# Counting equal keys inside a column of edges: one comparison per batch on shifted key rows, sums shared by VectorE and ScalarE, in place of one compare-and-sum per column

## The diff under test

The key rows are stored as 16-bit floats (key minus 1562), each column's 125 keys followed by 124 fillers that equal no key. One transfer for each turn loads partition p with a shift of p + 1 elements, so that it sees first the keys of the partitions behind it, then fillers. One comparison of 17 x 124 elements replaces the masked comparisons of 17 columns; it stands at the head of the turn, before `rows_of`. DVE sums the first 9 columns of its output after `sums_of`; ACT sums the other 8, each with one instruction that accumulates. As equals behind an edge are counted now, the look-up takes the running sum that includes the column, and the rank is that sum minus 1 minus the count.

```diff
+KW = 2 * EP - 1
+LATER = EP - 1
+OTHER_KEY = 2000.0
+ON_DVE = 9
...
-        key_rows = {o: nc.dram_tensor(f"key_rows_{o}", (EC, EP), F32).ap() for o in ("src", "dst")}
+        key_rows = {o: nc.dram_tensor(f"key_rows_{o}", (EC, KW), F16).ap() for o in ("src", "dst")}
...
             for n, o in enumerate(ORDERS):
-                key_load(n, o, 0, 0, first=n == 0)
-                key_load(n, o, 1, 1, first=n == 0)
-                with sp.Fori(0, (SC_TURNS - 3) // 2) as i:
-                    key_load(n, o, i * 2 + 2, 0)
-                    key_load(n, o, i * 2 + 3, 1)
-                key_load(n, o, SC_TURNS - 1, 0)
+                for t in range(SC_TURNS):
+                    if n or t > 1:
+                        sp.wait_ge(s_rused, t + n * SC_TURNS + (1 if t == 0 else 0))
+                    later = bass.AP(key_rows[o].tensor, t * SC_U * KW + 1, [[1, EP], [1, SC_U * KW - EP]])
+                    sp.dma_start(key_row[t % 2][:, 0:SC_U * KW - EP], later).then_inc(s_key[t % 2], 16)
...
-                            sums = R_part[g][:, part, :].rearrange("p (b c) -> p b c", c=SC_U + 1)[:, :, k]
+                            sums = R_part[g][:, part, :].rearrange("p (b c) -> p b c", c=SC_U + 1)[:, :, k + 1]
...
+            def count_later(n, t, g):
+
+                act.wait_ge(s_rused, t + (n * SC_TURNS + 2))
+                for k in range(ON_DVE, SC_U):
+                    last = nc.scalar.activation(R_seen[:, k - ON_DVE, :], R_same[g][:, k, :], ACT.Copy,
+                                                accum_out=R_rank[g][:, k:k + 1])
+                last.then_inc(s_later, 1)
+
             for n in range(2):
                 rank_copy(n, 0, 0)
                 with act.Fori(0, SC_TURNS // 2) as i:
+                    count_later(n, i * 2, 0)
                     rank_copy(n, i * 2 + 1, 1)
+                    count_later(n, i * 2 + 1, 1)
                     rank_copy(n, i * 2 + 2, 0)
+                count_later(n, SC_TURNS - 1, 0)
...
-                    v.tensor_copy(R_ks[g], R_keys[o][:, bass.ds(t * SC_U, SC_U)])
+                    v.tensor_scalar(R_ks[g], R_keys[o][:, bass.ds(t * SC_U, SC_U)], -float(MIDDLE), None, ALU.add)
...
-                def ranks_of(t, g):
+                def equals_of(t, g):
 
                     dve.wait_ge(s_rhot, t + (past + 1))
                     dve.wait_ge(s_key[g], t * 8 + (16 + n * 16 * USES_OF[g]) - 8 * g)
-                    for k in range(SC_U):
-                        ins = v.scalar_tensor_tensor(R_same[:, k, :], key_row[g][:, k, :], R_ks[g][:, k:k + 1], R_tri,
-                                                     ALU.is_equal, ALU.mult, accum_out=R_rank[g][:, k:k + 1])
-                    ins.then_inc(s_rused, 1)
+                    keys = key_row[g].rearrange("p (c n) -> p c n", n=KW)[:, :, 0:LATER]
+                    v.tensor_tensor(R_same[g], keys, R_ks[g].unsqueeze(2).to_broadcast([EP, SC_U, LATER]),
+                                    ALU.is_equal).then_inc(s_rused, 1)
+
+                def ranks_of(t, g):
+
+                    dve.wait_ge(s_rused, t + (past + 2))
+                    v.tensor_reduce(R_rank[g][:, 0:ON_DVE], R_same[g][:, 0:ON_DVE, :], AX.X, ALU.add)
                     dve.wait_ge(s_rlook, t + (past + 2))
                     picked = R_prod.rearrange("p (c b) -> p c b", b=B)
...
-                    dve.wait_ge(s_rused, t + (past + 2))
+                    dve.wait_ge(s_later, t + (past + 1))
                     if o == "src":
-                        L(v.tensor_tensor(S_pos[:, bass.ds(t * SC_U, SC_U)], R_rank[g], R_look, ALU.add))
+                        L(v.scalar_tensor_tensor(S_pos[:, bass.ds(t * SC_U, SC_U)], R_look, -1.0, R_rank[g], ALU.add, ALU.subtract))
...
                     for g in range(2):
+                        equals_of(i * 2 + g, g)
                         rows_of(i * 2 + g + 1, 1 - g)
                         sums_of(i * 2 + g, g)
                         ranks_of(i * 2 + g, g)
```

More of the change, by code:

```diff
@@ L231, in gnn_program @@
         S_local = A[0:EP, 8 * EC:9 * EC]
-        key_row = [X[0:EP, n * SC_U * EP:(n + 1) * SC_U * EP].rearrange("p (c n) -> p c n", n=EP) for n in range(2)]
+        key_row = [X[0:EP, n * SC_U * EP:(n + 1) * SC_U * EP].bitcast(F16)[:, 0:SC_U * KW] for n in range(2)]
         assert 13 * EC <= B * W and 14 * EC <= (B - 1) * D and 2 * SC_U * EP <= 10 * EC
@@ L278, in gnn_program @@
         R_turn = [HY[:, R_at + 3200 + n * 1088:R_at + 3200 + (n + 1) * 1088].bitcast(BF16).rearrange("p (c n) -> p c n", n=P) for n in range(2)]
-        R_tri = HY[0:EP, R_at + 5400:R_at + 5400 + EP]
-        R_same = HY[0:EP, R_at + 7900:R_at + 9000].bitcast(BF16)[:, 0:SC_U * EP].rearrange("p (c n) -> p c n", n=EP)
+        R_same = [HY[0:EP, R_at + 7900 + n * 1060:R_at + 7900 + n * 1060 + SC_U * LATER // 2].bitcast(BF16).rearrange("p (c n) -> p c n", n=LATER)
+                  for n in range(2)]
+        R_seen = HY[0:EP, R_at + 10020:R_at + 10020 + (SC_U - ON_DVE) * LATER // 2].bitcast(BF16).rearrange("p (c n) -> p c n", n=LATER)
         R_ks = [HY[0:EP, R_at + 5600 + n * 20:R_at + 5600 + n * 20 + SC_U] for n in range(2)]
@@ L286, in gnn_program @@
         R_keys = {"src": HY[0:EP, R_at + 5800:R_at + 5800 + EC], "dst": HY[0:EP, R_at + 6300:R_at + 6300 + EC]}
-        R_rows = {o: HY[0:107, R_at + 6800 + n * 4 * EP:R_at + 6800 + (n + 1) * 4 * EP] for n, o in enumerate(("src", "dst"))}
-        assert R_at + 9000 <= 2 * B * D
+        R_rows = {o: HY[0:107, R_at + 6800 + n * 2 * KW:R_at + 6800 + (n + 1) * 2 * KW].bitcast(F16).rearrange("p (k n) -> p k n", n=KW)
+                  for n, o in enumerate(("src", "dst"))}
+        assert R_at + 10020 + (SC_U - ON_DVE) * LATER // 2 <= 2 * B * D
         V4 = A[0:EP, 9 * EC:12 * EC].rearrange("p (f c) -> p f c", f=3)
@@ L346, in gnn_program @@
         s_keyf, s_key_ps, s_keyr, s_keyst = (sem(n) for n in ("keys_ready", "keys_turned", "key_rows_ready", "key_rows_stored"))
+        s_later = sem("later_equals_counted")
         s_key = [sem(f"key_rows_loaded{k}") for k in range(2)]
@@ L434, in _ @@
                 for k, (at, w) in enumerate(KEY_CHUNKS):
-                    sp.dma_start(key_rows[o][at:at + w, :], R_rows[o][0:w, k * EP:(k + 1) * EP]).then_inc(s_keyst, 16)
+                    sp.dma_start(key_rows[o][at:at + w, :], R_rows[o][0:w, k, :]).then_inc(s_keyst, 16)
             for n in VECS:
@@ L440, in _ @@
             sp.wait_ge(s_keyst, 16 * 2 * len(KEY_CHUNKS))
[L442 to L447, removed]
-            for n, o in enumerate(ORDERS):
-                key_load(n, o, 0, 0, first=n == 0)
-                key_load(n, o, 1, 1, first=n == 0)
-                with sp.Fori(0, (SC_TURNS - 3) // 2) as i:
-                    key_load(n, o, i * 2 + 2, 0)
-                    key_load(n, o, i * 2 + 3, 1)
-                key_load(n, o, SC_TURNS - 1, 0)
+            for n, o in enumerate(ORDERS):
+                for t in range(SC_TURNS):
[3 more added lines that the diff above has]
+                    sp.dma_start(key_row[t % 2][:, 0:SC_U * KW - EP], later).then_inc(s_key[t % 2], 16)
                 if n == 0:
@@ L1040, in keys @@
                     dve.wait_ge(s_key_ps, n + 1)
-                    v.tensor_copy(R_rows[o], ps[0:107, 6 + n, 0:4 * EP]).then_inc(s_keyr, 1)
+                    v.memset(R_rows[o][:, :, EP:KW], OTHER_KEY)
+                    L(v.tensor_scalar(R_rows[o][:, :, 0:EP], ps[0:107, 6 + n, 0:4 * EP].rearrange("p (k n) -> p k n", n=EP),
+                                      -float(MIDDLE), None, ALU.add))
+                    dve.sem_inc(s_keyr, 1)
             def gate():
@@ L1093, in rank @@
                 v.memset(R_open.rearrange("p (b c) -> p b c", c=SC_U + 1)[:, :, 0:1], 0.0)
-                L(v.tensor_tensor(R_tri, before_me[0:EP, 0:EP], ident[0:EP, 0:EP], ALU.add))
-                L(v.tensor_scalar(R_tri, R_tri, -1.0, 1.0, ALU.mult, ALU.add))
                 degrees(n, o)
@@ L1138, in ranks_of @@
                     L(v.tensor_reduce(R_look, picked, AX.X, ALU.add))
-                    dve.wait_ge(s_rused, t + (past + 2))
+                    dve.wait_ge(s_later, t + (past + 1))
                     if o == "src":
-                        L(v.tensor_tensor(S_pos[:, bass.ds(t * SC_U, SC_U)], R_rank[g], R_look, ALU.add))
+                        L(v.scalar_tensor_tensor(S_pos[:, bass.ds(t * SC_U, SC_U)], R_look, -1.0, R_rank[g], ALU.add, ALU.subtract))
                         return
-                    L(v.tensor_tensor(R_a, R_rank[g], R_look, ALU.add))
+                    L(v.scalar_tensor_tensor(R_a, R_look, -1.0, R_rank[g], ALU.add, ALU.subtract))
                     L(v.tensor_copy(R_i, R_a))
@@ L1157, in rank @@
                     order.leave(SC_TURNS // 2)
+                equals_of(SC_TURNS - 1, 0)
                 sums_of(SC_TURNS - 1, 0)
```

## What the kernel has to compute

```python
x = _layernorm(x + _L0_gnn_ref(x, edge_index, ...), axis=-1)   # attention, grouped by src
x = _layernorm(x + _L1_gnn_ref(x, edge_index, ...), axis=-1)   # three convolutions, by dst
x = _layernorm(x + _L2_gnn_ref(x, edge_index, ...), axis=-1)   # three attentions, by dst
x = _layernorm(x + _L3_gnn_ref(x, edge_index, edge_type_500, ...), axis=-1)   # relations, by dst
...
out = jax.ops.segment_sum(att[:, None] * h[col], row, num_segments=n)
```

## The kernel as it stood

| what | value |
|---|---|
| median of 3 runs | 7301.03 us (7299.18 to 7302.58) |
| profiled execution, its span | 7298.6 us, 7296.7 us |
| DVE busy over the span | 5379.5 us (74%) |
| stretch 110 to 420 us (turns of dst): DVE, PE, ACT, POOL busy | 293.59, 145.57, 56.40, 246.08 us of 310 |
| stretch 520 to 830 us (turns of src): DVE, PE, ACT, POOL busy | 288.27, 153.14, 58.76, 251.55 us of 310 |
| granted TensorE clock in both stretches | 1.00 |
| chain that ended last, whole span: DVE L1130 (the column counts) | 3% |

### One profiled run, no edit

How to read it: one execution, slowest core, us unless ns; L and a number is a source line. 1 busy time by engine, 2 the same in 40 slices (tenths; PEclk the granted TensorE clock), 3 DMA queues, 4 the chain that set the end, 5 groups by cost and what they waited for, 6 DMA issues and landing times.

```text
span 7296.7 us, 102423 instructions
## 1 busy us (share of the span) xinstructions
PE 4379.0 (60%) x26058; PEld 3024.2 (41%) x26058; DVE 5379.5 (74%) x13467; ACT 985.1 (14%) x1650; POOL 4481.3 (61%) x4446
## 2 busy tenths in 40 slices
PE   3425464677577657756774567745775557735654
PEld 2425314455444334433443544434453544423333
DVE  8999997788544454454447988889888888886665
ACT  0101000222200010010002022211222012210001
POOL 3888763677177637737775357752777337737771
PEclk9999966777766566666666677877877777866677
DMA  2313276233133323323335623373334623326662
GB/s 76 87 35 93 62 182 179 84 105 105 43 105 105 94 74 105 105 52 118 105 105 105 174 79 105 105 171 95 105 105 113 170 62 105 105 60 198 207 204 51
DMA packets 406559, 791.00 MB, mean 108 GB/s; under 512 B 94123, under 2 KB 245108, under 8 KB 400244
## 3 DMA queue, kind: packets, MB, share of 16 engines
q0 software_dynamic: 203680, 521.09, 27.5%
q1 hardware_dynamic: 162494, 232.29, 10.4%
q10 hardware_dynamic: 40320, 36.86, 1.6%
HBM read 699.21 MB, written 90.24 MB: 108 GB/s over the span
## 4 chain that ended last, share of the span: by engine, by line
POOL 33%; issue 25%; DVE 25%; PE 8%; DMA 6%; DVEq 2%; ACT 1%; POOLq 0%; ACTq 0%; SPq 0%
POOL G L566 33%; DMA G<-node_table,rows 3%; DVE HY L1130 3%; PE ps L769 3%; DVE HY L1507 2%; PE ps L821 2%; DVE HY L1181 1%; PE ps L818 1%; DVE HY L1495 1%; DMA G<-node_table_scaled,rows 1%; DVE HY L1180 1%; DVE acc L1384 1%; DVE OHK L1492 1%; PE ps L761 1%; DVE HY L1119 1%
## 5 line engine op out<-in xcount | busy, mean ns | idle before, releaser
L566 POOL DMA_INDIRECT G<-node_table,rows x3080 | 2920.2, 948 | 1699.0 <-issue 898.0
L1384 DVE TENSOR_TENSOR acc<-acc,ps 128x256 f32 (+2 forms) x3520 | 1489.9, 423 | 1074.4 <-PE ps L818 901.4
L821 PE MATMUL ps<-HY,OHA 128*128 128x264 f32 (+1 forms) x4400 | 1650.0, 522 | 902.1 <-DVE HY L1373 564.0
L821 PEld LDWEIGHTS ps<-HY,OHA 128*128 128x128 f32 x4400 | 1013.2, 250 | 1348.0 <-DVE HY L1373 746.9
L818 PE MATMUL ps<-G,OHA 128*128 128x256 f32 x2640 | 1207.6, 607 | 513.6 <-DMA G<-node_table,rows 477.9
L818 PEld LDWEIGHTS ps<-G,OHA 128*128 128x128 f32 x2640 | 703.8, 294 | 1016.5 <-DVE acc L1384 640.2
L1373 DVE TENSOR_TENSOR HY<-G,ps 128x512 f32<-128x512 f32 x880 | 603.0, 686 | 250.6 <-DMA G<-node_table,rows 226.6
L582 POOL DMA_INDIRECT RST<-relation_table,rec_dst x440 | 487.9, 1109 | 458.0 <-DMA relation_rows<-RST 360.6
L545 POOL DMA_INDIRECT records_dst<-stage,idx x425 | 616.9, 1452 | 143.8 <-issue 121.9
L566 POOL DMA_INDIRECT G<-node_table_scaled,rows x440 | 432.4, 983 | 246.0 <-issue 128.6
L702 PE MATMUL ps<-parts_a,HY 128*128 128x100 bf16 (+1 forms) x5280 | 334.4, 233 | 294.3 <-DVE HY L1495 293.7
(11 more groups left out here) (367 smaller groups left out, 5100.3 us busy)
## 6 DMA issues: line engine op xcount, KB each, us to landing
HY<-relation_rows SPq DMA_DIRECT2D x55, 1028.0 KB, 5.9
G<-node_table,rows POOLq DMA_INDIRECT x3080
OHA<-peer_low_rows_dst SPq DMA_DIRECT2D x165, 256.0 KB
relation_rows<-RST ACTq DMA_DIRECT2D x280, 128.5 KB
X<-key_rows_dst SPq DMA_DIRECT2D x25, 1037.6 KB
X<-key_rows_src SPq DMA_DIRECT2D x25, 1037.6 KB
node_table<-HY SPq DMA_DIRECT2D x7, 3200.0 KB
relation_rows<-RST SPq DMA_DIRECT2D x160, 128.5 KB
```

Source lines behind the costliest of these rows:

```text
L566: pool.indirect_dma_start(out=d_(k), out_offset=None, in_=t_, in_offset=bass.IndirectOffsetOnAxis(ap=rows[:, k, c_:c_ + 1], axis=0)).then_ ...
L821: last = nc.tensor.matmul(ps[:, bank, 0:w], OH[:, s, :], M[:, s, 0:w], start=True, stop=True)
L1384: v.tensor_tensor(part, part, ps[:, k % BANKS, 0:w], ALU.add).then_inc(s_psfree, 1)
```

## Timing with the edit

Change in run time: +1.1%.

The changed kernel takes 7381.35 us (median of 4 runs, 7381.03 to 7382.48); the kernel before took 7300.26 us beside it (7299.18 to 7302.58). The ratio is 1.0111 with a 95% interval of 1.0093 to 1.0128: 81 us slower.

What follows compares the result with a forecast made beforehand. VectorE was taken to pace the sort, with TensorE's look-up no longer covered: a turn of 2.35 + 2.93 + 6.12 + 0.1 + 1.75 = 13.25 us, 1.7 more, about 82 us over 50 turns, giving 7383 us, range 7335 to 7402.

Steps and rivals of the forecast that it cites:

- VectorE's work fall by 1.0 us a turn: VectorE in the sort: 4.66 us of counts go, a 2.35 us comparison and a 1.33 us sum come.
- the short sum: VectorE's sum of 1,116 elements, about 1.33 us, alone left beside TensorE's look-up after the change.
- the wait at some 2.5: VectorE after its 1.33 us sum: it must wait some 2.5 us for TensorE's look-up.
- the stretch from the one-hot rows to the end of the look-up with the wake-up: Sort turn: 6.12 us from the rows' end to the look-up's end stay, plus 0.1 for the wake-up.
- Nothing waited for ScalarE's sums: Sort turn: ScalarE's sums have most of a turn in which it is idle, so no wait was expected.
- a turn of 13.25 us: Src turn after the change: 2.35 + 2.93 + 6.12 + 0.1 + 1.75 us, 1.7 more; dst in the same order.
- 82 us in 50 turns: Whole sort: the longer turn times 50 turns, about 82 us of loss.
- the tail: End of VectorE's turn: taking up the look-up with the rest, 1.75 us.
- the 11.52 us taken for the turn of before: Src turn before the change (699.56 to 711.08): rows 2.93, running sums 2.18, counts 4.66, rest 1.75 us.
- nothing behind the sort waits for another engine long enough to absorb the loss: After the sort: no wait for another engine is long enough to absorb the about 82 us.
- The prediction's other side: TensorE's look-up under 3.77 us, done by the short sum's end: 50 us saved, 7251 us; chance of faster 0.06.
- The double rate for 16-bit keys: VectorE's comparison at double rate would cost 1.2 us and give about 7328 us, still slower.

## Review

### Why the prediction was right

The main cause of the 81 us: the change took the per-column counts out of the time in which TensorE's look-up runs, and put the comparison that replaces them ahead of the chain that leads to the look-up. VectorE, which paces the sort, now waits for TensorE 2.67 us in each of 50 turns (133.6 us in all), and the sort ends 75.7 us later. Three runs show that it is the place. With the old counts, and none of the new operations, moved to the head of the turn, the kernel lost 189 us through a wait of 3.90 us a turn. With all sums given back to VectorE, 1.03 us more work a turn, the kernel stayed at 7385 us, since that work fell into the wait. With the comparison put under the look-up, the wait fell to 0.28 us and the sort ended 29 us sooner than before the change.

Point by point:

- The prediction had VectorE's work fall by 1.0 us a turn and the turn grow all the same. So it was. The comparison was forecast at 2.35 us and took 2.355, the short sum at 1.33 and took 1.31, the wait at some 2.5 and took 2.67, the stretch from the one-hot rows to the end of the look-up with the wake-up at 6.22 and took 6.21 (763.51 to 769.72). Nothing waited for ScalarE's sums, as expected: without them the sort ended at the same time.
- The prediction had a turn of 13.25 us, 1.7 more than before, and 82 us in 50 turns. The sum does not close: 13.25 less 11.52 is 1.73, and 50 times that is 86.5 us, not 82. Measured, the sort's end moved by 75.7 us, 1.51 a turn, so the 82 are too large by 8 per cent and the 86.5 by 14. The turn is 13.12 us, as the comparison overlaps its neighbour and costs 2.28, and the tail took 1.71 where 1.75 was put in. And the 11.52 us taken for the turn of before were those of the shorter one: in the trace of before the turns alternate with 11.96 us (count to count, 692.71 to 704.67), after the change with 13.43 (771.43 to 784.86).
- That the total still came out at 81 is in part luck, as some 8 us came on top that were not forecast. They arise behind the first gather of the first layer, where the two programs are the same: from there to the end it takes 6050.1 us before and 6058.3 after. In the five other programs of this study it took between 6050.0 and 6059.2 us. In these two traces the last pass over the edges holds the difference (565.1 us before, 574.3 after). That pass took 565.1 us in both programs with the old key rows and 567.5 to 574.3 in all five with the new ones, but one of these five was as fast as before behind the first gather all the same, so the cause stays open.
- The prediction said that nothing behind the sort waits for another engine long enough to absorb the loss. Nothing was absorbed, but the sentence looked at the wrong risk. Beside the sort POOL scatters records, and the first layer waits for what follows the scatter too. The change slowed the scatter, by 50 us at its end. In the changed kernel this hides behind the late sort: what follows the scatter is done 40 us before VectorE's part, and with the comparison's hold-up of the scatter removed alone, the kernel still took 7373.5 us. But it is the next limit: with the wait for the look-up undone alone, the comparison put after the running sums, the sort ended 29 us sooner than before the change and the kernel still took 7370.7 us, as the scatter then ended 90 us later than before.
- The prediction's other side was a look-up done by the end of the short sum, with the saved 1.0 us a turn showing and 7251 us. TensorE was no quicker: the look-up took 3.81 us in the turn shown, where it had taken 3.77. And undoing the wait alone did not give such a time. With both undone, the comparison after the running sums and its 17 keys in PSUM, the kernel took 7270.7 us against 7300.9 before. So placed, the change gains 30 us; its first placing and one operand's memory turned that into a loss.
- The double rate for 16-bit keys, priced at 1.2 us for the comparison, did not come: 2,108 elements of the 16-bit key rows took 2.355 us, and 2,176 elements of the 32-bit one-hot comparison 2.419, the same time for each element.

### What to carry to other kernels

Before work is taken off the busiest engine, look at which other engine's work it covers; where the cover is only a little longer than what it hides (here by 0.72 us), only about that little can be gained (here, with the comparison under the look-up, the turn fell from 11.52 to 10.87 us), and the replacement must go into the same place. After one bound is lifted, look for the next path that ends nearly as late, as here POOL's scatter. Where GpSimd issues indirect transfers beside VectorE, look whether a long VectorE instruction with two tensors in SBUF delays them: here one operand in PSUM ended that at no cost in the instruction's own time (2.34 us against 2.35).

### What the hardware showed

An indirect transfer that POOL issued while VectorE ran the 2.35 us comparison of two SBUF tensors was held up until the comparison was over. With the comparison put after the running sums, 48 issues began while it ran; they took 3.12 us on average, where one beside no long VectorE instruction took 1.2, and each ended 1.06 to 1.07 us after the comparison had (in one place the comparison ran to 783.84 and the issue from 781.69 to 784.89, by the rounded times of the rows). The 13 issues that had begun before the comparison took 1.22 us on average, so what counts is which of the two started first. With one of the two tensors in PSUM, 88 issues that began during the comparison took 1.19 us on average. A reduction of 2.34 us with one SBUF input delayed none: with all sums on VectorE, 46 issues beside it took 1.19 us on average. The Trainium skill says this of inputs in SBUF too, in "SBUF — State Buffer", section "Who interferes with whom": a VectorE instruction with two SBUF inputs contends with a GpSimd instruction that reads SBUF, and a reduction does not. The same section also reports a probe in which a tensor-tensor instruction did not stall transfers issued by GpSimd; here, where each issue takes a list of indices from SBUF, the measurement says that it does.

The 17 short counts of the kernel before also read two SBUF tensors each, at 0.35 us apiece, and the issues beside them took 1.2 us. Whether this is their length or their form was not tried.
